# Small vectors on ScalarE's queue ahead of the weights, and the diagonal struck from the keys by GpSimd

## The chip, the cores and the metric

The kernel runs on one core of a Trainium2 chip. The metric is the device time of one execution in microseconds (us); the comparison is between medians of several executions. Engines are named as in the profile: PE (TensorE), DVE (VectorE), ACT (ScalarE), POOL (GpSimd) and SP (SyncE, which here only starts transfers).

## The reference

Input `x` is 4 x 256 x 256. A first part builds a 0/1 matrix per batch: the product of a column vector and a condition row, weighted by a softmax of `x`, with its diagonal set to minus infinity, and of its 65536 entries the 2560 largest become 1. That matrix goes through a feed-forward block whose activations and weights are quantized in blocks of 32, and is added to `x`. A second part runs a GRU over the 256 rows of the result, starting from the condition, and feeds its states to a feed-forward block with ternary weights and an RMS norm. Cut to what matters here:

```python
adj = emb_s * emb_t                      # fside (4,256,1) * cond (4,1,256)
att = softmax(attention_weights, -1) * (1.0 / sqrt(n))      # attention_weights = x
adj = adj * att
adj = adj.at[:, diag, diag].set(-inf)
_, idx = top_k(adj.reshape(g, n * n), 2560)
out = zeros((g, n * n)).at[rows, idx].set(1.0)
x = x + ffn0(out);  x = x + ffn1(gru(cond, x))
```

## The kernel before

All engines run their own instruction streams, written by hand, with semaphores between them; each queue is in order. The sequence is: load, softmax and keys (to 25 us), quantization of the first three weights (to 56 us), search for the 2560th largest key (to about 120 us), first feed-forward block and set-up of the GRU (to 147 us), and 256 GRU steps in eight blocks of 32, with the two feed-forward blocks of the neighbouring row blocks slotted into the steps.

What the change and the prediction's steps touch is the first 56 us:

- **Loads.** SP starts four transfers of `x` (L314, 256 KB each, semaphores `x_in`), then four small ones (L315 to L318) that put `fside`, `cond`, `b_ih` and `b_hh` as 28 rows of 128 into `rows`, then the weights `w0` gate, up and down (L320, L322; they bear the names w_g, w_u, w_d in the trace, 1 MB each), `whh`, `wih` (768 KB each) and `lnw` (L324 to L326). ACT starts `cond_bc` (L473), the condition spread over all partitions, 512 KB.
- **Columns.** PE waits for the four small vectors and turns `rows` into columns (L688). ACT copies them to `cols` (L476) and only then, its queue being in order, takes the exponentials of `x` (L481, two per batch), each batch behind DVE's row maxima `nrmax` (L1012).
- **adj.** DVE forms `st` from `cond_bc` and `cols` (L1021, eight), the reciprocals of the row sums (L1025, four) and `adj` (L1030, eight; it lies in bigA), in this order for all batches.
- **Keys.** `adj` is made an ordered 32-bit integer (flip L1035, key L1039) and split into two 16-bit halves: `khi` (L1044) and `klo` (L1045). The minimum with `offdiag`, a constant of 32767 off the diagonal and -32768 on it, strikes the diagonal from the upper half. POOL builds `offdiag` at the start (L353, L368, L372).
- **Weights.** DVE takes the block maxima of w0 (`block_max`, L1050), their powers of two (`block_power`, L1055 to L1059), POOL scales w_g (L377) and half of w_u (L379), ACT scales w_d (L498), and DVE rounds them all (L1081 to L1087). L384 on POOL is a reduction over partitions.
- **Search.** 16 passes of compare (L1096), count on PE and decide on the upper half, 16 on the lower.

Of the kernel before, what the change touches and what calls it, by code (L numbers as in the profile page):

```python
# [10 lines left out]
I16 = mybir.dt.int16  # L11
ALU = mybir.AluOpType
# [5 lines left out]
P = 128  # L18
# [7 lines left out]
def adaln_ffn_d2(  # L26
# [17 lines left out]
    B, T, H = x.shape  # L44
    I = w0_gate.shape[0]
    G = w_ih.shape[1]
    NJ = T // P
# [8 lines left out]
    with ExitStack() as ctx:  # L56
        def sb(name, shape, dt):
            return ctx.enter_context(nc.sbuf_tensor(name, shape, dt))
# [4 lines left out]
        def sem(name):  # L63
            return ctx.enter_context(nc.semaphore(name))
# [4 lines left out]
        rows = sb("rows", [8 + 8 + 6 + 6, P], F32)  # L69
# [10 lines left out]
        onesh = sb("onesh", [P, P], F16)  # L80
        meanf = sb("meanf", [P, P], F32)
        lowerh = sb("lowerh", [P, P], F16)
        offdiag = sb("offdiag", [P, NJ, H], I16)

        nrmax = sb("nrmax", [P, B, NJ], F32)
        rsum = sb("rsum", [P, B, NJ], F32)
# [7 lines left out]
        khi = sb("khi", [P, B, ROW], I16)  # L94
# [5 lines left out]
        base = [sb(f"base{s}", [P, B], F32) for s in range(2)]  # L100
# [58 lines left out]
        w1m = sb("w1m", [P, 512], F32)  # L159
# [36 lines left out]
        rows_in, cond_in = sem("rows_in"), sem("cond_in")  # L196
        w0_in = [sem(f"w0_in{n}") for n in range(3)]
        w1_in = [sem(f"w1_in{n}") for n in range(3)]
        wih_in, whh_in, lnw_in = sem("wih_in"), sem("whh_in"), sem("lnw_in")
        const0, const_ok = sem("const0"), sem("const_ok")  # L200
        cols_ps, cols_ok = sem("cols_ps"), sem("cols_ok")
        nrmax_ok, exp_ok, st_ok, rinv_ok, adj_ok = (sem(n) for n in ("nrmax_ok", "exp_ok", "st_ok", "rinv_ok", "adj_ok"))
        flip_ok, key_ok, khi_ok, klo_ok = (sem(n) for n in ("flip_ok", "key_ok", "khi_ok", "klo_ok"))
# [44 lines left out]
        def flat(ap):  # L248
            return ap.rearrange("p a b -> p (a b)")

        def blocks(ap):
            return ap.rearrange("p (n w) -> p n w", w=MXB)

        def over_blocks(ap):
            n = ap.shape[1]
            return ap.unsqueeze(2).broadcast_to([P, n, MXB])
# [54 lines left out]
        @block.sync  # L311
        def _(sp):
            for b in range(B):
                sp.dma_start(xs[:, b], x[b].rearrange("(j p) f -> p j f", p=P)).then_inc(x_in[b], 16)  # L314
            sp.dma_start(rows[0:8, :], fside.rearrange("b (j p) o -> (b j) (p o)", p=P)).then_inc(rows_in, 16)  # L315
            sp.dma_start(rows[8:16, :], cond.rearrange("b (c p) -> (b c) p", p=P)).then_inc(rows_in, 16)
            sp.dma_start(rows[16:22, :], b_ih.rearrange("(m p) -> m p", p=P)).then_inc(rows_in, 16)
            sp.dma_start(rows[22:28, :], b_hh.rearrange("(m p) -> m p", p=P)).then_inc(rows_in, 16)  # L318
            for n, w in enumerate((w0_gate, w0_up)):
                sp.dma_start(w0[n][:, :].rearrange("p (o k) -> p o k", k=H),  # L320
                             w.rearrange("(o p) k -> p o k", p=P)).then_inc(w0_in[n], 16)
            sp.dma_start(w0[2][:, :].rearrange("p (h i) -> p h i", i=I),  # L322
                         w0_down.rearrange("(h p) i -> p h i", p=P)).then_inc(w0_in[2], 16)
            sp.dma_start(whh[:, :, :], w_hh.rearrange("(c p) g -> p c g", p=P)).then_inc(whh_in, 16)  # L324
            sp.dma_start(wih[:, :, :], w_ih.rearrange("(c p) g -> p c g", p=P)).then_inc(wih_in, 16)
            sp.dma_start(lnw[:, :], ln_w.rearrange("(a i) -> a i", a=1).broadcast_to([P, I])).then_inc(lnw_in, 16)  # L326
            for n, w in enumerate((w1_gate, w1_up)):
                sp.wait_ge(wr_ok, n + 1)
                sp.dma_start(w1[n][:, :].rearrange("p (o k) -> p o k", k=H),
                             w.rearrange("(o p) k -> p o k", p=P)).then_inc(w1_in[n], 16)  # L330
            sp.wait_ge(wr_ok, 3)
            sp.dma_start(w1[2][:, :].rearrange("p (h i) -> p h i", i=I),
                         w1_down.rearrange("(h p) i -> p h i", p=P)).then_inc(w1_in[2], 16)

            def store(blk, at):

                sp.wait_ge(res_ok, blk + 1)
                for b in range(B):
                    sp.dma_start(out[b, bass.ds(at, STEPS), :], res[b * STEPS:(b + 1) * STEPS, :]).then_inc(out_ok, 16)

            store(0, 0)
            for i in range(NBLK // 2 - 1):
                store(i * 2 + 1, i * (2 * STEPS) + STEPS)
                store(i * 2 + 2, i * (2 * STEPS) + 2 * STEPS)
            store(NBLK - 1, (NBLK - 1) * STEPS)
            sp.wait_ge(out_ok, 16 * B * NBLK)
# [3 lines left out]
        def _(pool):  # L350
            nc.gpsimd.memset(ident[:, :], 0.0).then_inc(const0, 1)
            nc.gpsimd.memset(lowerh[:, :], 1.0).then_inc(const0, 1)
            nc.gpsimd.memset(w1m[:, :], 32767.0).then_inc(const0, 1)  # L353
            nc.gpsimd.memset(onesb[:, :], 1.0).then_inc(const_ok, 1)
            nc.gpsimd.memset(negh[:, :], -0.5).then_inc(const_ok, 1)
            nc.gpsimd.memset(magic[:, :], MAGIC).then_inc(const_ok, 1)
# [1 line left out]
            nc.gpsimd.memset(meanf[:, :], 1.0 / (I * H)).then_inc(const_ok, 1)  # L358
            for t, value in ((c_mean, 1.0 / I), (c_eps, 1e-6), (c_down, 2.0 ** -4), (c_up, 16.0)):
                nc.gpsimd.memset(t[:, :], value).then_inc(const_ok, 1)  # L360
            pool.wait_ge(const0, 3)
            nc.gpsimd.affine_select(out=ident[:, :], in_=ident[:, :], compare_op=ALU.not_equal, fill=1.0, base=0,
                                    pattern=[[-1, P]], channel_multiplier=1).then_inc(const0, 1)

            nc.gpsimd.affine_select(out=lowerh[:, :], in_=lowerh[:, :], compare_op=ALU.is_gt, fill=0.0, base=0,
                                    pattern=[[1, P]], channel_multiplier=-1).then_inc(const_ok, 1)
            for j in range(NJ):
                nc.gpsimd.affine_select(out=w1m[:, j * H:(j + 1) * H], in_=w1m[:, j * H:(j + 1) * H],  # L368
                                        compare_op=ALU.not_equal, fill=-32768.0, base=-P * j, pattern=[[1, H]],
                                        channel_multiplier=-1).then_inc(const0, 1)  # L370
            pool.wait_ge(const0, 6)
            nc.gpsimd.tensor_copy(flat(offdiag[:, :, :]), w1m[:, :]).then_inc(const_ok, 1)  # L372
            nc.gpsimd.tensor_copy(identb[:, :], ident[:, :]).then_inc(const_ok, 1)


            pool.wait_ge(mxp_ok, 4)
            nc.gpsimd.tensor_tensor(blocks(wn[0][:, :]), blocks(w0[0][:, :]), over_blocks(mxr[:, 0, :]), ALU.mult).then_inc(wn_ok, 1)  # L377
            pool.wait_ge(mxp_ok, 9)
# [91 lines left out]

        @block.scalar
        def _(act):
            act.dma_start(cond_bc[:, :, :].rearrange("p b f -> p (b f)"),  # L473
                          cond.rearrange("(a b) f -> a (b f)", a=1).broadcast_to([P, B * H])).then_inc(cond_in, 16)
            act.wait_ge(cols_ps, 1)
# [207 lines left out]

        @block.tensor
        def _(pe):
            pe.wait_ge(const0, 4)
            pe.wait_ge(rows_in, 64)
            nc.tensor.transpose(pk[3][:, 0:28], rows[:, :], ident[0:28, 0:28]).then_inc(cols_ps, 1)  # L688

# [29 lines left out]
                    for b in range(B):  # L719
                        mm = nc.tensor.transpose(pk[2 * j + c][:, b * P:(b + 1) * P], xs[:, b, j, c * P:(c + 1) * P], ident[:, :])  # L720
            mm.then_inc(xT_ps, 1)
            pe.wait_ge(const_ok, 12)
            for s in range(2):
                for n in range(32):
                    count(32 * s + n, n % 2, hit_ok, 64 * s + 2 * n)
# [282 lines left out]
        def _(dve):  # L1008
            v = nc.vector
# [27 lines left out]
            for b in range(B):  # L1037
                dve.wait_ge(flip_ok, b + 1)
                v.tensor_tensor(key[:, b, :], flat(adj[:, b, :, :]).bitcast(I32), flip[:, b, :], ALU.bitwise_xor).then_inc(key_ok, 1)  # L1039
            dve.wait_ge(const_ok, 12)  # L1040
            for b in range(B):
                dve.wait_ge(key_ok, b + 1)
                halves = key[:, b, :].bitcast(I16)
                v.tensor_tensor(khi[:, b, :], halves[:, 1::2], flat(offdiag[:, :, :]), ALU.min).then_inc(khi_ok, 1)  # L1044
                v.tensor_scalar(klo[:, b, :], halves[:, 0::2], -32768, None, ALU.bitwise_xor).then_inc(klo_ok, 1)  # L1045


# [80 lines left out]
                dve.wait_ge(try_ok, 32 * s + 34)  # L1128
                v.tensor_scalar(thr[s][:, :], try_at[s][:, :], -0.5, None, ALU.add).then_inc(thr_ok, 1)

            dve.wait_ge(khi_ok, B)
            search(0, khi)

            dve.wait_ge(thr_ok, 1)
# [330 lines left out]
```

## Time and profile before

| | |
|---|---|
| median of 3 runs | 584.49 us (582.68 to 585.27) |
| profiled execution, its own time | 585.28 us |
| its span in the trace | 583.6 us |
| PE, DVE, ACT, POOL busy | 79%, 75%, 53%, 15% of the span |
| mean granted TensorE clock | 0.529 of full speed |

The span is what the trace covers; the execution's own time has 1.68 us more around it. The busy shares are averages over stages with different limits, so they don't tell what a change in the first stage is worth. Times in the prediction count from the start of the span. The chain is followed back from the last instruction, at each step to what released it, so a row of it is time on the path that sets the end.

### The profile page before, as it was taken

What the parts mean: (1) busy time and instruction counts of PE and PEld (TensorE: products, weight loads), DVE (VectorE), ACT (ScalarE), POOL (GpSimd) and SP (SyncE); (2) the same over time, 40 slices, a digit from 0 to 9 for tenths busy, and PEclk for the clock granted to TensorE, in tenths of its full rate; (3) what the DMA queues carried; (4) which work ended last, traced back from release to release, by engine and by line L of the source; (5) the groups of instructions that cost most, each with busy time, mean ns of one, the idle gap of its engine ahead of it and who ended that gap; (6) DMA issues with size and microseconds to landing.
All of it is one profiled execution on the core that took longest, in us unless ns stands there. A gap on an engine that the chain in (4) does not pass through costs nothing.

```text
span 583.6 us, 24261 instructions
## 1 busy us (share of the span) xinstructions
PE 459.2 (79%) x9741; PEld 369.0 (63%) x9741; DVE 439.4 (75%) x2309; ACT 307.4 (53%) x1572; POOL 88.0 (15%) x194
## 2 busy tenths in 40 slices
PE   2000775755879999999999999999999999977762
PEld 2000564544669878867876887788678778866541
DVE  4999989998887688668758866875886687557543
ACT  4269886663456355545644554564455456444423
POOL 2040000010030006003200500320050032002002
PEclk9555556555655555555555555555555555555557
DMA  8404100000000000000000000000000000000000
GB/s 301 168 1 146 71 2 1 3 1 1 3 3 3 3 3 4 3 13 3 4 3 12 4 3 11 4 3 3 12 3 4 12 4 3 4 12 3 4 11 9
DMA packets 8329, 12.58 MB, mean 22 GB/s; under 512 B 764, under 2 KB 6936, under 8 KB 8216
## 3 DMA queue, kind: packets, MB, share of 16 engines
q1 hardware_dynamic: 8072, 10.50, 5.3%
q8 instruction: 76, 1.25, 0.9%
q10 hardware_dynamic: 144, 0.52, 0.2%
q14 instruction: 37, 0.30, 0.2%
HBM read 9.98 MB, written 1.05 MB: 19 GB/s over the span
## 4 chain that ended last, share of the span: by engine, by line
PE 67%; DVE 18%; ACT 8%; issue 4%; DMA 1%; POOL 1%; SPq 0%; POOLq 0%; DVEq 0%; ACTq 0%
PE pk L924 38%; PE psA L827 8%; PE psA L766 7%; PE psA L695 4%; DVE hpart L1380 3%; PE psB L801 2%; PE psB L699 2%; ACT cnt_sb L507 2%; PE psB L884 1%; ACT rrow L627 1%; DVE pk L1375 1%; ACT wq L498 1%; PE psB L792 1%; ACT zrow L629 1%; DVE mxa L1050 1%
## 5 line engine op out<-in xcount | busy, mean ns | idle before, releaser
L924 PE MATMUL pk<-hpart,whi 128*128 128x4 f16 (+1 forms) x5120 | 226.9, 167 | 0.0
L924 PE MATMUL pk<-hpart,wlo 128*128 128x4 f16 x3072 | 186.9, 168 | 24.3 <-DVE hpart L1380 19.2
L924 PEld LDWEIGHTS pk<-hpart,wlo 128*128 128x128 f16 x3072 | 142.6, 105 | 92.1 <-DVE hpart L1380 89.5
L924 PEld LDWEIGHTS pk<-hpart,whi 128*128 128x128 f16 x5120 | 195.7, 103 | 0.0
L627 ACT ACTIVATE rrow<-pk 128x8 f32<-128x8 f32 x256 | 46.3, 181 | 138.0 <-PE pk L924 136.2
L1375 DVE TENSOR_TENSOR_SCAN pk<-rrow,pk 128x24 f32<-128x24 f32 x256 | 54.2, 212 | 70.2 <-ACT rrow L627 58.6
L629 ACT ACTIVATE zrow<-pk 128x8 f32<-128x8 f32 x256 | 46.1, 180 | 63.0 <-PE pk L924 63.0
L1380 DVE TENSOR_TENSOR_SCAN hpart<-zrow,pk 128x24 f16<-128x24 f32 x256 | 52.1, 203 | 30.3 <-ACT pk L631 29.6
L695 PE MATMUL psA<-onesb,hit 128*128 128x1 bf16 x512 | 30.1, 169 | 45.9 <-DVE hit L1096 45.8
L827 PE MATMUL psA<-x1buf,wih 128*128 128x128 f32 x184 | 64.2, 459 | 0.5 <-DVE x1buf L1415 0.5
L695 PEld LDWEIGHTS psA<-onesb,hit 128*128 128x128 bf16 x512 | 23.5, 107 | 51.0 <-issue 43.5
L1385 DVE TENSOR_TENSOR hpart<-pk,hpart 128x8 f16<-128x8 f32 x256 | 44.3, 173 | 8.8
L634 ACT COPY pk<-gin 128x24 f32<-128x24 f32 x256 | 48.8, 191 | 1.6 <-PE pk L910 1.6
L827 PEld LDWEIGHTS psA<-x1buf,wih 128*128 128x128 f32 x184 | 47.1, 319 | 0.8 <-DVE x1buf L1415 0.8
L1382 DVE TENSOR_TENSOR_SCAN pk<-zrow,pk 128x24 f32<-128x24 f32 x256 | 47.6, 186 | 0.0
L631 ACT ACTIVATE pk<-pk 128x8 f32<-128x8 f32 x256 | 45.2, 177 | 0.5 <-DVE pk L1375 0.5
L1386 DVE TENSOR_SCALAR pk<-pk 128x8 f32<-128x8 f32 x256 | 42.3, 165 | 0.0
L1387 DVE COPY bigS<-pk 128x8 f32<-128x8 f32 x256 | 40.1, 157 | 0.0
L1096 DVE TENSOR_SCALAR hit<-khi,try_at 128x512 bf16<-128x512 int16 x128 | 39.3, 350 | 0.1
L766 PE MATMUL psA<-wq,hqT 128*128 128x256 bf16 x128 | 34.7, 407 | 0.8 <-ACT hqT L587 0.5
L425 POOL TENSOR_TENSOR c_g<-c_inv,wmean 128x1 f32<-128x1 f32 x8 | 1.5, 190 | 203.6 <-DVE c_inv L1300 203.6
L699 PE MATMUL psB<-cnt_sb,onesh 128*128 128x2 f16 x66 | 12.3, 187 | 16.8 <-ACT cnt_sb L507 16.8
(244 smaller groups left out, 751.5 us busy)
## 6 DMA issues: line engine op xcount, KB each, us to landing
w_g<-in_L_ffn_w_gate_dram SPq DMA_DIRECT2D x2, 1024.0 KB, 6.2
w_u<-in_L_ffn_w_up_dram SPq DMA_DIRECT2D x2, 1024.0 KB, 7.4
w_d<-in_L_ffn_w_down_dram SPq DMA_DIRECT2D x2, 1024.0 KB, 8.0
xs<-in_x_dram SPq DMA_DIRECT2D x4, 256.0 KB, 6.1
out_dram<-res SPq DMA_DIRECT2D x32, 32.0 KB, 1.6
whh<-in_L_cond_W_hh_dram SPq DMA_DIRECT2D x1, 768.0 KB, 9.7
wih<-in_L_cond_W_ih_dram SPq DMA_DIRECT2D x1, 768.0 KB, 10.9
cond_bc<-in_cond_dram ACTq DMA_DIRECT2D x1, 512.0 KB, 4.8
```

Source lines behind the costliest of these rows:

```text
L627: nc.scalar.activation(rrow[:, :, 2], ps_r[:, gate_cols(par, u)], ACT.Sigmoid, scale=inv_s).then_inc(r_ok, 1)
L629: nc.scalar.activation(zrow[:, :, 2], ps_z[:, gate_cols(par, u)], ACT.Sigmoid, scale=neg_s).then_inc(z_ok, 1)
L631: nc.scalar.activation(hrow[:, u % 2, :, 0], npre[:, :, 2], ACT.Tanh, scale=inv_s).then_inc(tanh_ok, 1)
L634: nc.scalar.copy(ps_n[:, 0:3 * GC], gin[:, par, u].rearrange("p g e -> p (g e)")).then_inc(ncopy_ok, 1)
L695: mm = nc.tensor.matmul(psA_bank[g][:, b % 2:b % 2 + 1], masks_of[masks][:, b, c * P:(c + 1) * P], onesb[:, 0:1], start=(c == 0), stop=(c ...
L766: return nc.tensor.matmul(ps[:, 256 * sub:256 * sub + 256], lhsT, wT[:, c, 512 * half + 256 * sub:512 * half + 256 * sub + 256], start=(c ...
L827: mm = nc.tensor.matmul(gi_at(nblk, j), wih[:, c, m * P:(m + 1) * P], x1buf[:, npar, c, :], start=(c == 0), stop=(c == KC - 1))
L924: mm = nc.tensor.matmul(o, lhsT, rhs, start=False, stop=(last is not None and k == KC - 1), skip_group_check=True)
L1375: v.tensor_tensor_scan(flat(npre[:, :, :]), flat(rrow[:, :, :]), ps_n[:, 0:3 * GC], 0.0, ALU.mult, ALU.add).then_inc(npre_ok, 1)
L1380: v.tensor_tensor_scan(flat(part[:, 0, :, :]), flat(zrow[:, :, :]), flat(hold), 0.0, ALU.mult, ALU.add).then_inc(hhi_ok, 1)
L1382: v.tensor_tensor_scan(flat(hnew), flat(zrow[:, :, :]), flat(hold), 0.0, ALU.mult, ALU.add).then_inc(h32_ok, 1)
L1385: v.tensor_tensor(part[:, 1, :, 2], hnew[:, :, 2], part[:, 0, :, 2], ALU.subtract).then_inc(hlo_ok, 1)
```

## The change

The four small transfers move from SP's queue to the front of ACT's, ahead of `cond_bc`. SP waits for `cond_bc` to land before it starts the weights. The constant `offdiag` goes, with its memset, two selects and a cast on POOL; `khi` becomes a plain copy of the upper halves. POOL then strikes the diagonal in `khi` itself, with one select by index per batch (512 elements per partition), after all four copies and all four `klo`, and ahead of its scaling of w_g. The search waits for these selects (`diag_ok`) instead of `khi_ok`. The counts of the constants' semaphores follow.

```diff
@@ sync
-            sp.dma_start(rows[0:8, :], fside.rearrange("b (j p) o -> (b j) (p o)", p=P)).then_inc(rows_in, 16)
-            sp.dma_start(rows[8:16, :], cond.rearrange("b (c p) -> (b c) p", p=P)).then_inc(rows_in, 16)
-            sp.dma_start(rows[16:22, :], b_ih.rearrange("(m p) -> m p", p=P)).then_inc(rows_in, 16)
-            sp.dma_start(rows[22:28, :], b_hh.rearrange("(m p) -> m p", p=P)).then_inc(rows_in, 16)
+            sp.wait_ge(cond_in, 16)
@@ gpsimd
-            nc.gpsimd.memset(w1m[:, :], 32767.0).then_inc(const0, 1)
...
-            pool.wait_ge(const0, 3)
+            pool.wait_ge(const0, 2)
...
-            for j in range(NJ):
-                nc.gpsimd.affine_select(out=w1m[:, j * H:(j + 1) * H], in_=w1m[:, j * H:(j + 1) * H],
-                                        compare_op=ALU.not_equal, fill=-32768.0, base=-P * j, pattern=[[1, H]],
-                                        channel_multiplier=-1).then_inc(const0, 1)
-            pool.wait_ge(const0, 6)
-            nc.gpsimd.tensor_copy(flat(offdiag[:, :, :]), w1m[:, :]).then_inc(const_ok, 1)
+            pool.wait_ge(const0, 3)
             nc.gpsimd.tensor_copy(identb[:, :], ident[:, :]).then_inc(const_ok, 1)
+            pool.wait_ge(khi_ok, B)
+            pool.wait_ge(klo_ok, B)
+            for b in range(B):
+                nc.gpsimd.affine_select(out=khi[:, b, :].rearrange("p (j f) -> p j f", j=NJ),
+                                        in_=khi[:, b, :].rearrange("p (j f) -> p j f", j=NJ),
+                                        compare_op=ALU.not_equal, fill=-32768.0, base=0, pattern=[[-P, NJ], [1, H]],
+                                        channel_multiplier=-1).then_inc(diag_ok, 1)
             pool.wait_ge(mxp_ok, 4)
@@ scalar
+            act.dma_start(rows[0:8, :], fside.rearrange("b (j p) o -> (b j) (p o)", p=P)).then_inc(rows_in, 16)
+            act.dma_start(rows[8:16, :], cond.rearrange("b (c p) -> (b c) p", p=P)).then_inc(rows_in, 16)
+            act.dma_start(rows[16:22, :], b_ih.rearrange("(m p) -> m p", p=P)).then_inc(rows_in, 16)
+            act.dma_start(rows[22:28, :], b_hh.rearrange("(m p) -> m p", p=P)).then_inc(rows_in, 16)
             act.dma_start(cond_bc[:, :, :].rearrange("p b f -> p (b f)"),
@@ tensor
-            pe.wait_ge(const0, 4)
+            pe.wait_ge(const0, 3)
...
-            pe.wait_ge(const_ok, 12)
+            pe.wait_ge(const_ok, 11)
@@ vector
-            dve.wait_ge(const_ok, 12)
+            dve.wait_ge(const_ok, 11)
...
-                v.tensor_tensor(khi[:, b, :], halves[:, 1::2], flat(offdiag[:, :, :]), ALU.min).then_inc(khi_ok, 1)
+                v.tensor_copy(khi[:, b, :], halves[:, 1::2]).then_inc(khi_ok, 1)
...
-            dve.wait_ge(khi_ok, B)
+            dve.wait_ge(diag_ok, B)
             search(0, khi)
```

## Rows read from the trace of the kernel before

**Rows 1.** The page: the chain by engine and by line, and one transfer's landing.

```profile
PE 67%; DVE 18%; ACT 8%; issue 4%; DMA 1%; POOL 1%; SPq 0%; POOLq 0%; DVEq 0%; ACTq 0%
PE pk L924 38%; PE psA L827 8%; PE psA L766 7%; PE psA L695 4%; DVE hpart L1380 3%; PE psB L801 2%; PE psB L699 2%; ACT cnt_sb L507 2%; PE psB L884 1%; ACT rrow L627 1%; DVE pk L1375 1%; ACT wq L498 1%; PE psB L792 1%; ACT zrow L629 1%; DVE mxa L1050 1%
...
out_dram<-res SPq DMA_DIRECT2D x32, 32.0 KB, 1.6
```

**Rows 2.** The chain in order of time to 62 us: start, duration, what.

```profile
4.01 5.42 DMA rows<-in_L_cond_b_hh_dram
...
10.05 3.95 ACT bigE L481 x16
...
21.11 0.60 DVE khi L1044
21.71 0.34 DVE klo L1045
...
24.86 2.21 DVE mxa L1050
```

**Rows 3.** Timeline of ACT: start, duration, what, idle before it.

```profile
0.79 0.42 ACTq L473 DMA_DIRECT2D cond_bc<-in_cond_dram  x1
...
9.87 0.18 ACT L476 COPY cols<-pk 128x28 f32<-128x28 f32 x1 [7.35 <-PE pk L688]
```

**Rows 4.** Timeline of DVE to 25 us.

```profile
6.04 0.69 DVE L1012 TENSOR_REDUCE nrmax<-xs 128x2 f32<-128x512 f32 x1 [6.04 <-DMA xs<-in_x_dram]
7.30 2.07 DVE L1012 TENSOR_REDUCE nrmax<-xs 128x2 f32<-128x512 f32 x3 [0.58 <-DMA xs<-in_x_dram]
...
10.17 2.19 DVE L1021 TENSOR_SCALAR bigS<-cond_bc,cols 128x256 f32<-128x256 f32 x8 [0.74 <-ACT cols L476]
12.27 0.22 DVE L1025 RECIPROCAL rinv<-rsum 128x2 f32<-128x2 f32 x2
...
14.11 3.25 DVE L1030 SCALAR_TENSOR_TENSOR bigA<-bigE,rinv,bigS 128x256 f32<-128x256 f32 x8
```

**Rows 5.** Timeline of SP's queue: when each transfer is issued.

```profile
2.81 0.41 SPq L315 DMA_DIRECT2D rows<-in_fside_BxSx_dram  x1
...
4.01 0.42 SPq L318 DMA_DIRECT2D rows<-in_L_cond_b_hh_dram  x1
4.47 0.39 SPq L320 DMA_DIRECT2D w_g<-in_L_ffn_w_gate_dram  x1
```

**Rows 6.** Transfers of the first 30 us: size and us from issue to landing.

```profile
w_g<-in_L_ffn_w_gate_dram SPq DMA_DIRECT2D x1, 1024.0 KB, 7.0
...
cond_bc<-in_cond_dram ACTq DMA_DIRECT2D x1, 512.0 KB, 4.8
```

**Rows 7.** Stretches: length, busy us of each engine, clock, DMA share, GB/s.

```profile
0.00:7.46 7.46, 0.00 (x0) 0.00 (x0) 0.84 (x2) 1.28 (x1) 3.85 (x22) 1.00 0.64 210
...
10.00:11.00 1.00, 0.80 (x4) 0.83 (x5) 0.83 (x4) 1.00 (x6) 0.00 (x0) 1.00 1.08 380
```

**Rows 8.** Timeline of DVE, 25 to 62 us.

```profile
28.02 2.23 DVE L1050 TENSOR_REDUCE mxa<-w_u 128x64 f32<-128x2048 f32 x1
...
36.94 1.21 DVE L1081 TENSOR_SCALAR w_g<-w_g 128x2048 int16<-128x2048 int16 x1
...
56.48 1.13 DVE L1096 TENSOR_SCALAR hit<-khi,try_at 128x512 bf16<-128x512 int16 x4
```

**Rows 9.** Groups of POOL to 50 us: busy us, mean ns, idle before.

```profile
L377 POOL TENSOR_TENSOR w_g<-w_g,mxr 128x2048 f32<-128x2048 f32 x1 | 3.6, 3636 | 23.4 <-DVE mxr L1059 23.4
L384 POOL PARTITION_ALL_REDUCE gred<-gmax x1 | 2.8, 2751 | 5.8 <-issue 5.8
...
L368 POOL TENSOR_SCALAR_AFFINE_SELECT w1m<-w1m 128x256 f32<-128x256 f32 x2 | 0.8, 399 | 0.0
...
L362 POOL TENSOR_SCALAR_AFFINE_SELECT ident<-ident 128x128 f32<-128x128 f32 x1 | 0.3, 293 | 0.3 <-issue 0.3
```

**Rows 10.** Timeline of PE: the recurrence's first products.

```profile
146.77 0.25 PE L924 MATMUL pk<-hpart,wlo 128*128 128x4 f16 x4
```

More of the change, by code:

```diff
@@ L82, in adaln_ffn_d2 @@
         lowerh = sb("lowerh", [P, P], F16)
-        offdiag = sb("offdiag", [P, NJ, H], I16)
         nrmax = sb("nrmax", [P, B, NJ], F32)
@@ L199, in adaln_ffn_d2 @@
         wih_in, whh_in, lnw_in = sem("wih_in"), sem("whh_in"), sem("lnw_in")
-        const0, const_ok = sem("const0"), sem("const_ok")
+        const0, const_ok, diag_ok = sem("const0"), sem("const_ok"), sem("diag_ok")
         cols_ps, cols_ok = sem("cols_ps"), sem("cols_ok")
```

## The prediction

> **What bounds the kernel now.** I read the page first: its table in 40 slices and its chain say that nearly three quarters of the time is a recurrence in which PE, DVE and ACT hand over to each other, step by step [rows 1]. The change touches none of it. So the question is whether the recurrence starts earlier, and the chain in order of time answers it for the first 60 us [rows 2]. The reader is to see there that up to 9.4 us the chain is a transfer (the last of the four small vectors, 5.42 us), then 3.95 us of exponentials on ACT, and from 14 us on DVE, which goes on with next to no gap to 56.5 us: adj, flip, key, the halves of the keys, the weights' blocks. Whatever takes time out of the stretch before 24.86 us moves all that follows, as long as no transfer and no other engine is late for the new time.
>
> **The first 14 us.** ACT's timeline shows why the vectors cost so much: its queue is in order, and the copy of the vectors (L476) stands ahead of the exponentials (L481). It idles 7.35 us for that copy, though DVE had the first maximum ready at 6.73 us (6.04 + 0.69) and all of them at 9.37 us [rows 3, 4]. DVE waits as well: its st products (L1021) need the vectors, and its reciprocals (L1025) the last exponential. The vectors are late because they stand behind x on SP's queue: issued from 2.81 to 4.43 us, landed at 4.01 + 5.42 = 9.43 us, just after x, whose last part was there by 8.68 us (start of the last of three reductions back to back). The broadcast condition, alone on ACT's queue and 512 KB, took 4.8 us from issue to landing, beside x [rows 2, 5, 6].
>
> Part 1, **four vectors first on ACT's queue.** On SP the four issues took 1.66 us with their gaps, 2.81 to 4.47 [rows 5]. I use that for ACT: vectors issued from 0.79 to 2.4 us, condition issued at 2.45 to 2.87 us instead of 0.79, table load from about 2.9 to 4.2 us. The shortest landing that the trace has, 1.6 us for an output of 32 KB [rows 1], puts the vectors at 4.0 us; I take 4.5 us, so the transpose and the copy, 0.6 us with their handovers (9.43 to 10.05, the start of the exponentials), are done near 5.2 us, ahead of every other need [rows 2, 3].
>
> Then x sets the start. x and the condition are 1.57 MB, and 0.0 to 7.46 us moved 210 GB/s x 7.46 us = 1.57 MB [rows 7]; weights stood behind x, so they took little of this. The same bytes still have to come, but for the first 1.66 us x no longer shares with the condition. Late bound: x lands no earlier than before, the maxima end at 9.37 us. Then eight st products, start to start (2.19 - 0.35)/7 = 0.26 us, 2.1 us in all, and four reciprocals with handover, 0.3 us (two took 0.22) [rows 4]: adj starts at 11.8 instead of 14.11, 2.3 us earlier. Early bound: x comes well before, and st is held by the condition, 2.45 + 4.8 = 7.25 us; adj starts at 9.7, a gain of 4.4. Between: from 2.2 to 3.9 us x runs alone, at 380 GB/s as the weights did later [rows 7], then both share some 280 GB/s (1.57 MB over the 5.3 us from 2.2 to 7.46 is 300); x's bytes are through at about 6.8 us, landed 1.0 us later (before, x's last part was through at 7.46 us at the latest and landed by 8.68), maxima end at 8.5 us, adj starts at 10.9: 3.2 us earlier. ACT's exponentials, two per batch in 3.95/4 = 0.99 us, follow the last maximum and end at 9.5 us, inside the 2.1 us of st. I take 3.1 us, between 2.3 and 4.4.
>
> The Trainium skill ("DMA: Bandwidth & Descriptors", section "Issuing engines are not separate DMA queues") says that transfers started by different engines run on the same 16 DMA engines and interleave, so that spreading them saves only the issuing time. By it the vectors would be just 2 us earlier, which is the second rival.
>
> Part 2, **weights behind the condition.** SP now waits for it, to about 7.3 us, and queues w_g, w_u, w_d, whh, wih, lnw behind, then sleeps on wr_ok as before. w_g was issued at 4.47 and landed in 7.0 us with x ahead of it; now 7.4 + 7.0 = 14.4 us at worst. The three w carry 1.05 MB each, 2.8 us at 380 GB/s: w_u lands by 17.2, w_d by 20.0 and whh by 22.1 us [rows 5, 6, 7]. DVE's reductions want w_g at 24.86 - 4.1 = 20.8, w_u at 28.02 - 4.1 = 23.9, w_d 2.2 us after it, whh another 2.2 us and more after that [rows 2, 8]. All are covered by 6 us or more; cost 0. wih and lnw are read only when the selection is over, far behind.
>
> Part 3, **the keys.** The two-input min (L1044) becomes a copy with the same strided source as L1045, which takes one input. In the chain they cost 0.60 and 0.34 us each [rows 2]. The trace has no such copy: at worst it costs as much as the min (gain 0), at best what the unstrided L1096 does, four in 1.13 us, 0.28 us each (gain 4 x 0.32 = 1.3) [rows 8]. I take L1045's price, the same source and width: 4 x 0.26 = 1.0 us.
>
> Part 4, **the diagonal on GpSimd.** Four selects of 512 wait for the last klo (20.8 us in the new time), which DVE doesn't wait for until 56.48 - 4.1 = 52.4 us. POOL's selects took 293 ns for 128 and 399 ns for 256 elements, 0.83 ns more per element, so 0.61 us for 512, 2.4 us for four; at the two-input price of L377 (3636/2048 = 1.8 ns) 3.7 us [rows 9]. Queued behind is L377, the scaling of w_g, which waits for L1059, and DVE is through with that at 28.02 - 24.86 = 3.2 us after the keys; so four selects are done 0.8 us before, or at the dear price 0.5 us late. DVE needs L377's result 36.94 - 24.86 = 12.1 us after the keys, and L377 takes 3.64, so the selects may take 8.3 us before anyone is late. Cost 0. The removed constants (a memset, two selects, a cast) ran in idle time: gain 0.
>
> The selects now run beside DVE's block_max and block_power. In the trace POOL's L377 ran beside the block_max of w_u, 2.23 us, and that of w_g had POOL idle, 2.21 us in the chain: no cost is visible [rows 2, 8, 9]. The Trainium skill ("SBUF — State Buffer", section "Who interferes with whom") has DVE and GpSimd share one pair of ports, held for a whole instruction: a reduction never contends, a scalar operation in a two-port mode or with two SBUF inputs does. By it L1055 could wait for the fourth select, about 0.4 us, and the sum would be 3.7 instead of 4.1.
>
> **Sum.** 3.1 + 1.0 = 4.1 us. The profiled execution had 583.6 us of span inside 585.28 us; 585.28 - 4.1 = 581.2. It lies 0.8 us above the median, 584.49, against which I forecast: 580.4 us. Its own range, 2.3 + 1.0 to 4.4 + 1.0 us of gain, is 579.1 to 581.2. A measurement of this kernel can tell about 0.5%, 2.9 us, from no change.
>
> **Rivals.** (1) Likeliest, as summed, 580.4: 0.55. (2) The vectors don't come early: they gain only their earlier issue, 2 us, and land at 7.4 instead of 9.43. Against it: the condition on ACT's queue landed ahead of x's second part. ACT then copies at 7.9, ends the exponentials at 12.0, adj starts at 12.1, gain 2.0 + 1.0, 581.5: 0.15. (3) The keys' part doesn't do what it says: the copy is as dear as the min, because a stride of two is no fast source, or what it saves is lost on DVE waiting for selects. Against it: L1045 has this stride and is fast. 3.1 + 0, 581.4: 0.15. (4) The head gets shorter but the gain is lost before the recurrence, by something tied to the clock time and not to the chain, 584: 0.10. For it: POOL stood still for 5.8 us before L384 with no releaser that the trace shows, so not every start follows the chain [rows 9]. Against it: no such gap is on the chain of the first 60 us [rows 2]. (5) Slower: the selects. That same 5.8 us could come ahead of them, and with 2.4 us of work they last 8.2, right at the cover of 8.3. To eat the 4.1 us as well they must last over 12.4 us, 3.1 us each; at 4 us each DVE would wait 7.7 us at L1081 and the time be 588.1: 0.05.
>
> **How the numbers follow.** Cases 2 and 3 lie at the bound of 0.5%, half of each beyond it, and of case 1 nine in ten: 0.50 + 0.15 = 0.65 faster. Slower is case 5, 0.05; the rest, 0.30, is the same. The range takes all of case 1 with 0.4 us of spread between runs below, and cases 2 and 3 and the near end of case 4 above: 578.6 to 583.2.
>
> **What would show it.** The changed profile should have L1012's last end at 8.0 to 9.4 us, ACT's first exponential right after the first maximum, L1030 starting between 9.7 and 11.8 us, the keys' copy at 0.34 us in the chain, block_max of w_g starting near 20.8 us without a wait on its transfer, four selects of 0.6 us on POOL, L377 released by DVE, and the first count of the search 4 us earlier than 56.48 [rows 8]. A wait of L1050 on a transfer, of L1081 on POOL, or a recurrence starting less than 3 us earlier than 146.77 us would make it wrong [rows 10].

## The result, and the profile after

The changed kernel takes 582.37 us in the median of 6 executions (581.47 to 582.84); before takes 584.61 us beside it (6, 582.68 to 585.27). The ratio is 0.9966, 95% interval 0.9950 to 0.9981: 2.2 us faster, clear of zero, and short of the 4.1 us that were forecast and of the 2.9 us that were set as the mark of "faster". (The ratios here and below come from all executions and can differ a little from the quotient of the two medians.) The time lies inside the stated range, but the size of the gain is off by nearly half.

The two profiled executions mislead here: 585.28 us before, 581.47 us after, 3.8 us apart, which would have looked like the forecast come true. Below is where these 3.8 us are, and which of them repeat. Line numbers of the changed kernel are up to five apart from those of before (L1012 is L1013, L1030 is L1031, L1096 is L1097, L924 is L925).

DVE's timeline of the changed kernel; columns are start, duration, instruction, and in brackets the idle time before it with what ended it. It answers to [rows 4] and [rows 8].

```profile
3.60 1.41 DVE L1013 TENSOR_REDUCE nrmax<-xs 128x2 f32<-128x512 f32 x2 [3.60 <-DMA xs<-in_x_dram]
8.39 1.35 DVE L1013 TENSOR_REDUCE nrmax<-xs 128x2 f32<-128x512 f32 x2 [3.38 <-DMA xs<-in_x_dram]
...
9.97 1.92 DVE L1022 TENSOR_SCALAR bigS<-cond_bc,cols 128x256 f32<-128x256 f32 x7
11.81 0.34 DVE L1026 RECIPROCAL rinv<-rsum 128x2 f32<-128x2 f32 x4
12.07 3.23 DVE L1031 SCALAR_TENSOR_TENSOR bigA<-bigE,rinv,bigS 128x256 f32<-128x256 f32 x8
...
18.97 0.41 DVE L1045 COPY khi<-bigE 128x512 int16<-128x512 int16 x1
...
21.66 2.27 DVE L1051 TENSOR_REDUCE mxa<-w_g 128x64 f32<-128x2048 f32 x1
23.96 0.37 DVE L1056 TENSOR_SCALAR mxr<-mxa 128x64 int32<-128x64 int32 x1
24.37 0.20 DVE L1058 TENSOR_SCALAR mxs<-mxr 128x64 f32<-128x64 f32 x1
```

The first two parts of x are there at 3.6 and 4.3 us, 2.4 and 3.0 us earlier than before, but the third comes 4 us after the second, and the maxima end at 9.74 us, later than the 9.37 of before. adj starts at 12.07 instead of 14.11. From there to the first block maximum DVE is 1.07 us shorter (9.59 against 24.77 - 14.11 = 10.66).

The chain in order of time says what the head now hangs on, where [rows 2] had the small vectors and then ACT:

```profile
1.80 6.57 DMA xs<-in_x_dram
...
19.05 0.34 DVE khi L1045
19.39 0.34 DVE klo L1046
...
21.73 2.20 DVE mxa L1051
...
53.53 0.36 DVE hit L1097
```

ACT's and POOL's timelines, to [rows 3] and [rows 9]:

```profile
2.44 0.36 ACTq L474 DMA_DIRECT2D cond_bc<-in_cond_dram  x1
...
6.66 0.18 ACT L477 COPY cols<-pk 128x28 f32<-128x28 f32 x1 [2.54 <-PE pk L689]
```

```profile
21.95 2.34 POOL L369 TENSOR_SCALAR_AFFINE_SELECT khi<-khi 128x512 int16<-128x512 int16 x4 [18.98 <-DVE klo L1046]
25.23 3.64 POOL L374 TENSOR_TENSOR w_g<-w_g,mxr 128x2048 f32<-128x2048 f32 x1 [0.95 <-DVE mxr L1060]
```

The search starts at 53.53 us, 2.95 earlier than 56.48: 2.04 from adj's start, 1.07 from the keys, 0.17 given back at L1056. What is left of the 3.8 us lies behind it. The windows of both kernels over the second stage (search to the recurrence) and the recurrence, first after, then before; the number ahead of the last two is the granted clock of TensorE:

```profile
53.53:142.38 88.85, 55.54 (x725) 42.22 (x726) 80.42 (x348) 60.39 (x247) 1.78 (x6) 0.96 0.04 13
142.38:556.30 413.92, 389.23 (x8963) 316.48 (x8963) 302.73 (x1864) 208.55 (x1182) 68.58 (x147) 0.50 0.02 5
```

```profile
56.48:146.77 90.29, 57.49 (x724) 44.54 (x725) 80.71 (x348) 60.24 (x246) 1.79 (x6) 0.54 0.04 13
146.77:560.20 413.43, 389.15 (x8965) 316.43 (x8963) 303.08 (x1864) 209.10 (x1184) 68.63 (x147) 0.50 0.02 5
```

The second stage is 1.44 us shorter, the recurrence 0.49 longer. All of the 1.44 us falls in its last part, the 32-bit products of L827, which ran at 2.4 GHz in this execution and at 1.2 GHz in that of before:

```profile
138.10:142.40 4.30, 3.44 (x30) 3.25 (x31) 4.12 (x12) 2.15 (x5) 0.00 (x0) 1.00 0.01 4
```

```profile
140.90:146.80 5.90, 5.84 (x31) 5.76 (x32) 4.39 (x13) 1.94 (x4) 0.00 (x0) 0.52 0.01 3
```

Four products took 0.69 us in the first and 1.20 in the second. Most executions don't have this. The last part ran at 2.4 GHz in three profiles (this one, run 1 and run 9) and took 4.3 us in each, against 5.5 to 6.0 in the others; each of the three executions is the shortest of its comparison, 0.9 to 1.7 us below the median. So it is in the profile's 3.8 us and not in the median's gain. All three profiles are of kernels with the whole change, so whether the kernel before has such executions as often is not shown. The mean clock doesn't tell: the three had 0.62, 0.62 and 0.53, and run 10's profile, with 0.62, had its last part at 1.2 GHz. What sets the clock there stays open.

### The profile page after: what moved, and what is told of

Read it like the earlier page. It is cut to its first block, busy times and chain, and to the rows that moved or that the text cites. A ratio compares the mean times of both kernels' runs of the same rounds, so it can differ in the third digit from the quotient of the medians.

```text
span 579.7 us, 24264 instructions
## 1 busy us (share of the span) xinstructions
PE 457.5 (79%) x9741; PEld 366.7 (63%) x9741; DVE 437.6 (75%) x2309; ACT 307.1 (53%) x1572; POOL 88.6 (15%) x194
## 4 chain that ended last, share of the span: by engine, by line
PE 65%; DVE 20%; ACT 7%; issue 5%; DMA 1%; POOL 1%; SPq 0%; DVEq 0%; POOLq 0%; ACTq 0%
PE pk L925 38%; PE psA L828 8%; PE psA L767 7%; PE psA L696 4%; DVE hpart L1381 3%; PE psB L802 2%; PE psB L700 2%; ACT cnt_sb L508 2%; ACT rrow L628 2%; PE psB L885 1%; DVE pk L1376 1%; ACT wq L499 1%; PE psB L793 1%; ACT zrow L630 1%; DMA xs<-in_x_dram 1%
## 5 line engine op out<-in xcount | busy, mean ns | idle before, releaser
L925 PE MATMUL pk<-hpart,whi 128*128 128x4 f16 (+1 forms) x5120 | 226.8, 167 | 0.0
L925 PE MATMUL pk<-hpart,wlo 128*128 128x4 f16 x3072 | 186.9, 168 | 24.3 <-DVE hpart L1381 19.2
L925 PEld LDWEIGHTS pk<-hpart,wlo 128*128 128x128 f16 x3072 | 142.7, 105 | 92.2 <-DVE hpart L1381 89.6
L925 PEld LDWEIGHTS pk<-hpart,whi 128*128 128x128 f16 x5120 | 195.8, 103 | 0.0
L828 PE MATMUL psA<-x1buf,wih 128*128 128x128 f32 x184 | 62.3, 446 | 0.5 <-DVE x1buf L1416 0.5
L828 PEld LDWEIGHTS psA<-x1buf,wih 128*128 128x128 f32 x184 | 45.4, 307 | 0.8 <-DVE x1buf L1416 0.8
L1097 DVE TENSOR_SCALAR hit<-khi,try_at 128x512 bf16<-128x512 int16 x128 | 39.2, 350 | 0.1
```

The lines of the kernel that those rows point to most:

```text
L828: mm = nc.tensor.matmul(gi_at(nblk, j), wih[:, c, m * P:(m + 1) * P], x1buf[:, npar, c, :], start=(c == 0), stop=(c == KC - 1))
L925: mm = nc.tensor.matmul(o, lhsT, rhs, start=False, stop=(last is not None and k == KC - 1), skip_group_check=True)
```

## The experiments

Two questions stood open. Why are x's last two parts late? And why is the median gain 2.2 to 2.5 us, when the searches of the profiles start 2.95 us apart? Every time below is a median, with the median of before in the same comparison.

**1. The changed kernel again.** 

> The changed kernel once more, to see which part of its head repeats. Theory A (the gain was mis-sized because x's last two parts land late, behind the condition): the last row maximum again starts at 9.0 to 9.3 us, adj at 11.8 to 12.3, the search at 53.3 to 53.8 us, and the time is 2.2 to 3.0 us below before. Theory B (the head gains about 3 us, but something after 60 us gives back 0.7): the time is 2.2 us below before although the head repeats, and the stretch from the start of the search to the start of the recurrence, or the recurrence itself, is longer by 0.7 us than before's 90.3 us (146.77 - 56.48) and 436.8 us.

Measured: 582.32 us against 584.78, ratio 0.9963 (0.9950 to 0.9976). Maxima to 9.39, adj at 11.71, search at 53.19, recurrence at 141.95 us, again with the fast clock at its end (88.76 us for the second stage, 413.78 for the recurrence). The late third part repeats (8.07 us), so theory A holds for it. But theory B has a share: the recurrence is 0.4 us longer than before's 413.43, as in the first profile (413.92).

**2. The transfers alone.**

```diff
-            sp.dma_start(rows[0:8, :], ...)    # and the other three
+            sp.wait_ge(cond_in, 16)
...
+            act.dma_start(rows[0:8, :], ...)   # ahead of cond_bc; offdiag and the min stay
```

> The kernel before with only the transfers changed: small vectors first on ACT's queue, weights behind the condition; the constant offdiag and the min stay. Theory A: adj starts at about 12.1 instead of 14.11, so 2.0 us of gain, time 582.6. If the two parts add up, this and the keys' part alone sum to the change's own gain. The forecast (x lands no later than before) would give an adj start of 11.0 and 3.1 us.

Measured: 583.11 us against 584.78, ratio 0.9974 (0.9965 to 0.9983), a gain of 1.7. adj at 11.92 us, as theory A had it; the forecast's 11.0 is ruled out a third time. Its recurrence, from its start to the end of the trace, took 436.91 us, nearly before's 436.83.

**3. The keys alone.**

```diff
-                v.tensor_tensor(khi[:, b, :], halves[:, 1::2], flat(offdiag[:, :, :]), ALU.min).then_inc(khi_ok, 1)
+                v.tensor_copy(khi[:, b, :], halves[:, 1::2]).then_inc(khi_ok, 1)
...
+            # GpSimd's four selects; the transfers stay as before
```

> The changed kernel with the old queues: only the copy and GpSimd's selects. If the selects hold DVE for a moment: halves of the keys 1.04 us shorter, L1056's first operation 0.37 instead of 0.20 us, net 0.87 us, time 583.7. If there is no such hold: 1.04 us, 583.6. If the copies saved nothing: 584.6. adj starts at 14.1 as before.

Measured: 584.26 us against 584.78, ratio 1.0000 (0.9991 to 1.0009). The trace has the step as forecast: from adj's start to the block maximum 9.60 instead of 10.66 us, and L1055 held up at 0.37 instead of 0.20 us:

```profile
13.49 3.25 DVE L1030 SCALAR_TENSOR_TENSOR bigA<-bigE,rinv,bigS 128x256 f32<-128x256 f32 x8
...
20.41 0.42 DVE L1044 COPY khi<-bigE 128x512 int16<-128x512 int16 x1
...
23.09 2.28 DVE L1050 TENSOR_REDUCE mxa<-w_g 128x64 f32<-128x2048 f32 x1
25.41 0.37 DVE L1055 TENSOR_SCALAR mxr<-mxa 128x64 int32<-128x64 int32 x1
```

So 0.9 us in the trace up to the search, 0.5 between the medians, and a ratio of 1.0000 with an interval that reaches 0.5: the timing alone shows no gain. Part of the gap is in the trace: from the recurrence's start to the end it took 437.15 us, 0.3 more than before. And adj started at 13.49, not at 14.1 as expected, though the transfers and the work of ACT and DVE ahead of it are those of before. That was the first sign that the old head itself varies.

**4. The condition behind x.**

```diff
-            sp.wait_ge(cond_in, 16)
+            sp.dma_start(cond_bc[:, :, :].rearrange("p b f -> p (b f)"), ...)   # on SP, behind x
...
-            act.dma_start(cond_bc[:, :, :].rearrange("p b f -> p (b f)"), ...)
```

> The changed kernel, but the condition goes on SP's queue behind x and ahead of the weights, and SP waits for nothing. Theory A (x loses its share to the condition's transfer when both are under way from two queues): x's four parts land by about 5.5 us, the condition by 7.0; the row maxima end near 6.3, ACT's exponentials become the bound behind the copy of the vectors (6.4 to 10.4 us), adj starts at 10.5, time 580.8 to 581.1. Theory C (it is the four small transfers on ACT's queue that hold x up, not the condition): x's third part still lands at 8 us or later, adj starts at 12 or later, time 582.4 or more.

Measured: 582.83 us against 584.78, ratio 0.9966 (0.9955 to 0.9978). x is whole at 6.94 us instead of 9.04, so the condition beside it is what held it, and theory C falls. (Theory A had hoped for 5.5 us.) But the time did not follow, because a new wait took the place of the old:

```profile
6.29 1.36 DVE L1012 TENSOR_REDUCE nrmax<-xs 128x2 f32<-128x512 f32 x2 [1.31 <-DMA xs<-in_x_dram]
...
9.29 2.19 DVE L1021 TENSOR_SCALAR bigS<-cond_bc,cols 128x256 f32<-128x256 f32 x8 [1.59 <-DMA cond_bc<-in_cond_dram]
```

The condition landed at 9.26 us, not at 7.0, and adj started at 11.65. That the time is even above the changed kernel's lies behind the head: the recurrence took 437.94 us to the end in this profile, 1.1 more than before, with no cause found.

**5. Before, once more, for its profile.** 

> The kernel before once more, for its profile. The search starts 3.0 to 3.3 us earlier in the changed kernel's two profiles than in the one of before, the median only 2.2 to 2.5 us. Theory D (the profiled execution of before had a slow head): adj starts at 13.4 to 13.7 here instead of 14.11, and the search at 55.8 to 56.1; the head's gain is then 2.3 to 2.9 us and nothing is lost later. Theory B (something later gives back 0.7 us): adj starts at 14.0 to 14.2 again, and the recurrence is shorter than the changed kernel's.

Measured: 584.21 us against 584.27, ratio 1.0000 (0.9991 to 1.0009). Theory D holds for the head, and by more than it said:

```profile
7.28 2.01 DVE L1012 TENSOR_REDUCE nrmax<-xs 128x2 f32<-128x512 f32 x3 [0.26 <-DMA xs<-in_x_dram]
...
12.96 0.17 DVE L1025 RECIPROCAL rinv<-rsum 128x2 f32<-128x2 f32 x1 [0.81 <-ACT bigE L481]
13.05 3.25 DVE L1030 SCALAR_TENSOR_TENSOR bigA<-bigE,rinv,bigS 128x256 f32<-128x256 f32 x8
```

adj at 13.05, search at 55.42 us. The small vectors landed at 8.36 us here, at 8.80 in run 3 and at 9.42 in the profile on which the forecast was built, and adj follows them: 13.05, 13.49, 14.11, mean 13.55. The new transfers gave 12.07, 11.71, 11.92 and, in run 9, 11.87, mean 11.89. The first part of the change is thus worth 1.7 us, the keys 1.07 - 0.17 = 0.9, together 2.6; measured 2.2 and 2.5.

But theory B, which had the recurrence shorter here than in the changed kernel, is right too. The recurrence of before in this profile, then that of the changed kernel in run 1:

```profile
145.47:558.85 413.38, 388.68 (x8963) 316.11 (x8963) 303.00 (x1864) 208.75 (x1182) 68.62 (x147) 0.51 0.02 5
141.95:555.73 413.78, 389.06 (x8963) 316.30 (x8963) 302.91 (x1864) 208.84 (x1182) 68.64 (x147) 0.50 0.02 5
```

Both profiles of before have 413.4 us, both of the changed kernel 413.8 to 413.9. So some 0.4 us of the head's 2.6 are lost again far behind the change, which leaves 2.2. Two profiles of each are few, and why the recurrence takes longer was not found.

**6. Everything on SP's queue.**

```diff
+            sp.dma_start(cond_bc...)   # behind x
+            sp.dma_start(rows[0:8, :], ...)   # and the other three, behind the condition
-            act.dma_start(...)   # all five
```

> Everything on SP's queue: x, the condition, the small vectors, the weights; ACT's queue has no transfer. In the last runs x's third part landed 2 us after its second, even with the condition behind x, where the second had come 0.7 us after the first. Theory C (the small transfers beside x make this hole): no hole, x's parts at 3.6, 4.3, 5.0, 5.6 us. Theory F (the hole belongs to x's own third transfer, whatever is beside it): x's third part at 6.2 us again. adj is bound by the vectors' landing behind the condition, 12 us or later; the time is no better than the changed kernel's.

Measured: 585.15 us against 584.27, ratio 1.0016 (1.0007 to 1.0026), the only version slower than before: the vectors land at 9.88, adj starts at 14.57 us. x's third part came at 5.94 us, 1.7 us after the second at 4.23, with nothing at all on ACT's queue. So theory F was nearer than C: about 1 us of the hole belongs to x's own third transfer. The fourth part came only at 7.9 us, 1 us later than in run 4, where the condition stood behind x too. So x can be late with nothing beside it on the other queue as well; why, neither run shows.

**7. A quarter of the condition.** The row of one batch is spread and used for all, so the selection is another one.

```diff
-                          cond.rearrange("(a b) f -> a (b f)", a=1).broadcast_to([P, B * H])).then_inc(cond_in, 16)
+            act.dma_start(cond_bc[:, 0, :], cond[0:1, :].broadcast_to([P, H])).then_inc(cond_in, 16)
```

> The changed kernel with the broadcast of one batch's condition (128 KB instead of 512), used for all four batches, so the selection differs. Theory A (the condition's transfer is what delays x's last two parts): x's last part lands at 6.5 to 7.2 instead of 8.7 to 9.0 us, row maxima end at 7.3 to 7.9, adj starts at 10.0 to 10.6, time 580.7 to 581.4. Theory C (the small vectors do): x's last part at 8.3 us or later.

Measured: 581.15 us against 584.27, ratio 0.9951 (0.9936 to 0.9966). x is whole at 7.22 instead of 8.7 to 9.0 us, maxima end at 7.93, adj starts at 10.26 us. The small vectors were all still there, so theory A holds: three quarters of the condition's bytes cost x's last part 1.5 to 1.8 us.

**8. The condition ahead of the vectors on ACT's queue** (the two swapped in the changed kernel). 

> The changed kernel with the condition ahead of the small vectors on ACT's queue. Theory A: it overlaps x's first part again, so the first maximum starts at 6.0 to 6.6 us and the last at 8.0 to 8.7; the vectors land right behind the condition at 6.3 to 7.3 us; adj starts at 11.3 to 11.8, 0 to 0.5 us ahead of the changed kernel; the weights start 2.5 us earlier and change nothing. Time 581.9 to 582.4. Rival: the vectors queue up behind x as on SP and land after 8.5 us, adj at 13 or later, time 583.5.

Measured: 582.61 us against 584.27, ratio 0.9973 (0.9964 to 0.9982). x comes as in before (6.57 to 8.61 us), the vectors land at 7.49 us, ACT copies them at 7.94 and becomes the bound again, adj starts at 12.17 us, 0.4 later than expected. Either order costs someone.

**9. The selects behind GpSimd's weight scalings** (moved behind L376, nothing else). 

> The changed kernel with GpSimd's four selects behind its two weight scalings instead of ahead of them. If the selects hold DVE's L1056: it takes 0.20 instead of 0.37 us, and the distance from the block maxima of w_g to L1058 is 2.55 instead of 2.71 us as before the change; the selects then run beside DVE's rounding of w_g, L1082 to L1086, where one-input operations may be held instead, 0 to 2 us. If nothing holds anything: all distances on DVE equal those of before. Time within 0.3 us of the changed kernel either way, or up to 2 us above it if the selects hold the rounding.

Measured: 583.72 us against 584.57, ratio 0.9987 (0.9978 to 0.9996). POOL's timeline, then DVE's:

```profile
32.57 6.81 POOL L375 TENSOR_SCALAR_AFFINE_SELECT khi<-khi 128x512 int16<-128x512 int16 x4
```

```profile
23.77 0.20 DVE L1056 TENSOR_SCALAR mxr<-mxa 128x64 int32<-128x64 int32 x1
...
33.62 1.64 DVE L1082 TENSOR_SCALAR w_g<-w_g 128x2048 int16<-128x2048 int16 x1
35.30 0.99 DVE L1084 TENSOR_SCALAR w_g<-w_g 128x2048 bf16<-128x2048 bf16 x1
36.32 2.58 DVE L1086 SCALAR_TENSOR_TENSOR w_g<-w_g 128x2048 f32<-128x2048 f32 x1
```

L1056 is back at 0.20 us, so the selects did hold it in the changed kernel. In their new place the same four selects take 6.81 instead of 2.34 us and add 0.43, 0.30 and 0.29 us (another 0.30 at L1088) to DVE's operations beside them, 1.3 us in all; the search starts at 54.48 us. The place that the change chose, beside a reduction, is the cheap one.

**10. Without SP's wait.**

```diff
-            sp.wait_ge(cond_in, 16)
```

> The changed kernel without SP's wait for the condition: the weights queue right behind x. Theory A (transfers that are under way together take from each other): the condition, alone from about 7 us on in the changed kernel, now shares with the weights and lands at 9 to 10 instead of 7.8 to 8.3 us, st waits for it, adj starts at 11.9 to 12.7; x itself, ahead of the weights in its queue, lands within 0.3 us of before. Time 582.4 to 583.2. Rival: the wait buys nothing, and adj starts at 11.7 to 12.1.

Measured: 583.62 us against 584.57, ratio 0.9980 (0.9971 to 0.9988), 1.3 us above the changed kernel.

```profile
4.79 0.69 DVE L1012 TENSOR_REDUCE nrmax<-xs 128x2 f32<-128x512 f32 x1 [0.56 <-DMA xs<-in_x_dram]
9.55 1.47 DVE L1012 TENSOR_REDUCE nrmax<-xs 128x2 f32<-128x512 f32 x2 [4.07 <-DMA xs<-in_x_dram]
```

The condition landed at 9.94 us, as expected. But x, which stands ahead of the weights in the same queue and was expected within 0.3 us of its old place, came whole at 10.31 us, and adj at 13.34, later than expected. The wait, costed at 0, is worth 1.3 us.

**11. The condition spread by PE.** ACT also takes the exponentials of two batches ahead of its copy of the vectors, and the weights stand right behind x again.

```diff
-            act.dma_start(cond_bc[:, :, :].rearrange("p b f -> p (b f)"), ...)
-            sp.wait_ge(cond_in, 16)
+            for k in range(8):
+                mm = nc.tensor.matmul(psB[:, k * P:(k + 1) * P], pick[:, k * P:(k + 1) * P], rows[:, :], start=True, stop=True)
...
-                    v.tensor_scalar(st[:, b, j, :], cond_bc[:, b, :],
+                    v.tensor_scalar(st[:, b, j, :], psB[:, b * H:(b + 1) * H],
```

> The changed kernel without the condition's broadcast transfer: PE spreads the condition over the partitions with eight products of the small vectors into PSUM, st reads it there, ACT takes the exponentials of two batches before it copies the vectors, and SP waits for nothing. Theory A: x's last part lands at 6.2 to 7.2 us, row maxima end near 7.5, adj starts at 9.4 to 10.4, time 580.2 to 581.2, 1.2 to 2.1 us below the changed kernel. Theory C (the small vectors delay x): x's last part at 8 us or later, adj at 11.4 or later, time 582 or more.

Measured: 582.16 us against 584.57, ratio 0.9956 (0.9943 to 0.9969). The transfer is gone and x is whole at 7.65 us, later than the 6.2 to 7.2 expected, and its third part came 2.7 us after the second, so the condition is not all that makes it late. What was won there went into two new costs: PE's products end late, so st starts at 8.81, and from PSUM eight of st take 3.29 us instead of 2.19. adj starts at 12.28 us. No gain over the change.

**12. The condition behind x, and the weights behind the condition.** Runs 4 and 10 point here.

```diff
+            sp.dma_start(cond_bc[:, :, :].rearrange("p b f -> p (b f)"), ...)   # behind x
             sp.wait_ge(cond_in, 16)
...
-            act.dma_start(cond_bc[:, :, :].rearrange("p b f -> p (b f)"), ...)
```

> The changed kernel with the condition on SP's queue behind x (as in the run with it there), and the weights behind a wait for it (as in the changed kernel): x, condition and weights one after the other, only the small vectors beside them. Theory A (what is under way together takes from each other, the weights too): x's last part lands at 6.5 to 7.2 us, the condition at 7.8 to 8.3 instead of 9.3 us, st starts there, adj at 10.2 to 10.7, the search at 51.7 to 52.2, time 580.8 to 581.4, 1.0 to 1.5 us below the changed kernel. Rival (the condition's transfer is slow by itself, 2.3 us and more behind x whatever follows it): it lands at 9.2 us again, adj at 11.6, time 582.3 to 582.8.

Measured: 581.04 us against 584.52, ratio 0.9943 (0.9926 to 0.9961), the best of all.

```profile
6.17 1.43 DVE L1013 TENSOR_REDUCE nrmax<-xs 128x2 f32<-128x512 f32 x2 [1.24 <-DMA xs<-in_x_dram]
...
8.14 2.19 DVE L1022 TENSOR_SCALAR bigS<-cond_bc,cols 128x256 f32<-128x256 f32 x8 [0.49 <-DMA cond_bc<-in_cond_dram]
...
10.51 3.23 DVE L1031 SCALAR_TENSOR_TENSOR bigA<-bigE,rinv,bigS 128x256 f32<-128x256 f32 x8
```

x is whole at 6.90, the condition there at 8.12, adj at 10.51, search at 51.99 us: each inside what theory A gave. Its median is 1.3 us below the changed kernel's, its adj 1.2 to 1.6 us earlier; the intervals of the two ratios still overlap.

## Why the prediction was wrong

- **What bounds the head: right.** The vectors on SP's queue were what ACT waited for, and taking them out made the wait go away (the copy at 6.66 instead of 9.87 us), although they landed at 6.2 and not at 4.5 us. The old trace's landing was, however, the latest of three, which put 0.6 us into the forecast that the mean of the three doesn't have.
- **Part 1, x's landing: the step that failed.** The forecast had x alone for 1.66 us and then sharing 280 GB/s, whole at 7.8 us, maxima ended at 8.5. Measured 9.04 and 8.68 us, maxima to 9.74 and 9.39, past the late bound in the first and at it in the second; that bound had x landing as in before, with the maxima ended at 9.37. x did run alone at first, at 323 GB/s from 3 to 4 us; but then the condition, moved 1.65 us later, fell beside x's last parts instead of its first. The forecast's 6.8 us for x's bytes gives each of the two half of the 280 GB/s. Measured, x got much less; the changed kernel from 5 to 6 us (queue 10 is ACT's, queue 1 SP's: packets, MB, share of the transfers' engines):

```profile
q10 hardware_dynamic: 45, 0.15, 73.9%
q1 hardware_dynamic: 55, 0.05, 16.0%
```

  From 5 to 7 us x had 0.16 of the 0.56 MB. Run 7, with a quarter of the condition, had x whole 1.5 to 1.8 us earlier: that share of the delay is shown to be the condition's. The rest is not: from 4 to 5 us x moved only 0.08 MB and the condition only 0.03, together 109 GB/s. The term of 3.1 us measured 2.04 in the profile and 1.7 between the means of all profiles.
- **The steps behind the maxima: right.** Eight st and four reciprocals cost 12.07 - 9.71 = 2.36 us, forecast 2.4; the exponentials hid behind them.
- **Part 2, the weights: cover right, worth wrong.** w_g was there by 8.30 + 5.3 = 13.6 us and nobody waited. But the wait was costed as harmless when it is a gain: without it the median is 1.3 us higher (run 10).
- **Part 3, the keys: right,** 0.34 us per copy, 1.07 us in all, forecast 1.0.
- **Part 4, the selects: right in size,** 2.34 us forecast as 2.4, and inside their cover (POOL idled 0.95 us for DVE afterwards). What was costed at 0 cost 0.17 us at L1056 (L1055 of before). The rule quoted from the Trainium skill ("SBUF — State Buffer", "Who interferes with whom") has such an operation wait, and the trace agrees: L1056 took 0.37 us beside the fourth select and 0.20 in run 9, where the selects slowed DVE's rounding instead; the forecast named it and left it out of the sum. The hold was 0.17 us, not the 0.4 worked out.
- **The other rule,** from "DMA: Bandwidth & Descriptors", "Issuing engines are not separate DMA queues": that the transfers interleave on the same engines is what runs 4, 7 and 12 show; that spreading them saves only issuing time is not what happened to the vectors, issued 1.9 us earlier and landed 2.9 us earlier in the mean (5.5 to 6.4 us in four profiles, 8.4 to 9.4 in the three with the old transfers).
- **Rivals.** Vectors that don't come early, a copy as dear as the min, and selects that last 8 us: none happened. The second rival's start of adj, 12.1 us, was met all the same, but by luck: x's maxima held it, and not ACT's copy. The fourth, a gain lost further on, happened in small: 0.4 us in the recurrence.
- **The signs.** The recurrence started 4.39 us before 146.77, so by that sign the forecast looked right; 1.4 us of it are the second stage, shorter by the fast clock of this execution. The start of adj, outside its 9.7 to 11.8 us, and the search, 2.95 instead of 4 us earlier, showed the miss.

The sum of the terms would have been 1.7 + 1.07 - 0.17 = 2.6 us, and 2.2 with the 0.4 that the recurrence took back.

## What to carry to other kernels

When a transfer is moved, ask what it lies beside afterwards: moving the broadcast 1.65 us later took the bandwidth from the part of x that was needed last. Putting x and the broadcast in the order of need on one queue, with a wait ahead of the bulk that nobody needs yet and only the small vectors on the other queue, had a median 1.3 us below the changed kernel's, though the intervals still overlap. And where a stage starts with loads, take more than one profile before costing it: three profiles of the same head put adj at 13.05, 13.49 and 14.11 us, a spread of 1.1 us in a forecast of 3. Look at the end of the chain too: of 3.8 us between two profiles, 1.4 were a stretch that happened to run at the fast clock.

## What the hardware showed that was not expected

- A broadcast in rows of 4 KB beside x in rows of 1 KB, the kernel before from 3 to 4 us (queue 10 is ACT's, queue 1 SP's: packets, MB, share of the transfers' engines), and then the changed kernel in the same microsecond, with the condition not yet under way:

```profile
q10 hardware_dynamic: 55, 0.21, 61.6%
q1 hardware_dynamic: 58, 0.06, 19.4%
```

```profile
q1 hardware_dynamic: 336, 0.32, 116.8%
q10 hardware_dynamic: 28, 0.01, 3.1%
```

  In the first the two queues are nearly even packet for packet, so the one with rows of 4 KB gets more than three times the bytes. It is not always so even: the changed kernel from 6 to 7 us had 64 packets of queue 10 and 117 of queue 1, 0.25 and 0.11 MB.
- x's third 256 KB came 1.7 us after the second with no other queue in use (run 6), where the second came 0.65 us after the first. Weights queued right behind x, with the condition on the other queue, made x 1.3 us later still (run 10); with the condition between x and the weights on SP's queue they did not (6.94 us in run 4, 6.90 in run 12). All of this is measured and none of it explained.
- GpSimd's selects of 512 int16 took 0.6 us each beside a reduction and 1.7 us each beside DVE's rounding, and slowed it by 1.3 us.
- Four 32-bit products took 0.69 us at 2.4 GHz and 1.20 us at 1.2 GHz.
